# FFN stacks: attention values laid out through DRAM in five transfers a sequence, and another order of steps

### What does this kernel compute?

```python
def local_attention(q, k, v):            # 16 heads of 64, windows of 32 positions
    look = lambda t: concat([window before, window itself])
    sim = einsum('bhwie,bhwje->bhwij', bq, look(bk)) * 8.0
    attn = softmax(where(mask, -big, sim))
    return einsum('bhwij,bhwje->bhwie', attn, look(bv))

def attn_layer(x, ...):
    q, k, v = split(x @ Wqkv)
    q, k = l2norm(q) * qs, l2norm(k) * ks
    q, k = rotary(q), rotary(k)
    return local_attention(q, k, v) @ Wo

def ffn_layer(x, ...):
    a, gate = split(layernorm(x) @ W1 + b1)
    return a * gelu(gate) @ W2 + b2

def stack(x):                            # 6 layers
    for i in range(6):
        x = attn_layer(shift_tokens(x), ...) + x
        x = ffn_layer(shift_tokens(x), ...) + x
    return x

x = x + 0.5 * stack(layernorm(x))
x = x + recurrence(layernorm(x))         # 1024 steps, not touched by the change
x = x + 0.5 * stack(layernorm(x))
```

### What does the change do?

The last window is no longer carried by itself. `save` writes all of a block's values to a DRAM tensor that holds every position of the sequence behind a window of zeros, and `win` reads them back in four transfers: the windows before and the windows themselves, for each half of the heads. `tail` and `edge` are gone. SyncE's own order of the two goes through a semaphore of its own. All five lists of steps are new: among others `turn` and the norms move from one turn ahead to two, and `pv` from one ahead to none. The division of the softmax stays on GpSimd.

```diff
--- before.py
+++ after.py
@@ -39,31 +39,31 @@
 
 
 PE_ORDER = [
-    ("wo", 0, 0), ("turn_k", 0, 1), ("cent", 0, 0), ("turn_q", 0, 1), ("var", 0, 0), ("turn_k", 1, 1),
-    ("score", 0, 1), ("turn_q", 1, 1), ("bc", 0, 0), ("k", 0, 2), ("score", 1, 1), ("q", 0, 2), ("up", 0, 0),
-    ("q", 1, 2), ("k", 1, 2), ("up", 1, 0), ("pturn", 0, 1), ("pv", 0, 1), ("up", 2, 0), ("pturn", 1, 1),
-    ("v", 1, 2), ("pv", 1, 1), ("v", 0, 2), ("down", 0, 0)]
+    ("k", 1, 2), ("k", 0, 2), ("pv", 0, 0), ("pturn", 1, 0), ("q", 0, 2), ("pv", 1, 0), ("q", 1, 2),
+    ("wo", 0, 0), ("score", 0, 1), ("cent", 0, 0), ("v", 0, 2), ("var", 0, 0), ("score", 1, 1),
+    ("turn_k", 0, 2), ("v", 1, 2), ("bc", 0, 0), ("turn_q", 0, 2), ("up", 0, 0), ("up", 1, 0),
+    ("turn_q", 1, 2), ("turn_k", 1, 2), ("up", 2, 0), ("pturn", 0, 1), ("down", 0, 0)]
 ACT_ORDER = [
-    ("oout", 1, 0), ("xcopy", 0, 2), ("vout", 0, 1), ("vout", 1, 1), ("tout_k", 0, 1), ("csq", 0, 0),
-    ("tout_q", 0, 1), ("tout_k", 1, 1), ("diag", 0, 0), ("tout_q", 1, 1), ("sq_k", 0, 2), ("exp", 0, 1),
-    ("sq_q", 0, 2), ("sq_q", 1, 2), ("exp", 1, 1), ("gelu", 0, 0), ("pout", 0, 1), ("sq_k", 1, 2),
-    ("oout", 0, 1), ("gelu", 1, 0), ("gelu", 2, 0), ("pout", 1, 1)]
+    ("xcopy", 0, 2), ("pout", 0, 0), ("sq_k", 1, 2), ("sq_k", 0, 2), ("oout", 0, 0), ("pout", 1, 0),
+    ("sq_q", 0, 2), ("oout", 1, 0), ("sq_q", 1, 2), ("csq", 0, 0), ("vout", 0, 2), ("exp", 0, 1),
+    ("tout_k", 0, 2), ("diag", 0, 0), ("vout", 1, 2), ("exp", 1, 1), ("tout_q", 0, 2), ("gelu", 0, 0),
+    ("gelu", 1, 0), ("tout_q", 1, 2), ("gelu", 2, 0), ("tout_k", 1, 2)]
 DVE_ORDER = [
-    ("res", 0, 0), ("eps", 0, 0), ("max", 0, 1), ("xn", 0, 0), ("rot_k", 0, 2), ("max", 1, 1), ("psum", 0, 1),
-    ("rot_q", 0, 2), ("rot_q", 1, 2), ("psum", 1, 1), ("g", 0, 0), ("rot_k", 1, 2), ("sum_k", 0, 2),
-    ("sum_q", 1, 2), ("sum_q", 0, 2), ("g", 1, 0), ("sum_k", 1, 2), ("g", 2, 0), ("chain", 0, 2),
+    ("rot_k", 1, 2), ("rot_k", 0, 2), ("sum_k", 0, 2), ("sum_k", 1, 2), ("sum_q", 0, 2), ("rot_q", 0, 2),
+    ("sum_q", 1, 2), ("chain", 0, 2), ("res", 0, 0), ("max", 0, 1), ("rot_q", 1, 2), ("eps", 0, 0),
+    ("max", 1, 1), ("xn", 0, 0), ("psum", 0, 1), ("psum", 1, 1), ("g", 0, 0), ("g", 1, 0), ("g", 2, 0),
     ("xres", 0, 0)]
 POOL_ORDER = [
-    ("add_q", 0, 1), ("add_q", 1, 1), ("add_k", 1, 1), ("nrm_k", 0, 1), ("nrm_q", 0, 1), ("nrm_k", 1, 1),
-    ("nrm_q", 1, 1), ("pow", 0, 0), ("rtab", 0, 2), ("prob", 0, 1), ("add_k", 0, 2), ("prob", 1, 1)]
+    ("rtab", 0, 2), ("add_k", 0, 2), ("add_q", 0, 2), ("add_k", 1, 2), ("nrm_k", 1, 2), ("nrm_k", 0, 2),
+    ("nrm_q", 0, 2), ("pow", 0, 0), ("add_q", 1, 2), ("nrm_q", 1, 2), ("prob", 0, 1), ("prob", 1, 1)]
 SP_ORDER = [
-    ("edge", 1, 1), ("win", 1, 1), ("edge", 0, 1), ("tail", 1, 1), ("tail", 0, 1), ("win", 0, 1)]
+    ("win", 0, 0), ("save", 0, 1), ("win", 1, 0), ("save", 1, 1)]
 
 AHEAD = {(name, b): ahead for order in (PE_ORDER, ACT_ORDER, DVE_ORDER, POOL_ORDER, SP_ORDER) for name, b, ahead in order}
 DEEP = max(AHEAD.values())
 
 PER = {"q": 2, "k": 2, "v": 2, "sq_q": 2, "sq_k": 2, "rot_q": 2, "rot_k": 2, "turn_q": 2, "turn_k": 2, "tout_q": 2,
-       "tout_k": 2, "vout": 2, "pturn": 2, "pout": 2, "tail": 16, "edge": 32, "win": 224}
+       "tout_k": 2, "vout": 2, "pturn": 2, "pout": 2, "save": 16, "win": 64}
 
 EMPTIES = {"q": ("rot_q",), "k": ("rot_k",), "v": ("vout",), "turn_q": ("tout_q",),
            "turn_k": ("tout_k",), "pturn": ("pout",)}
@@ -218,6 +218,7 @@
         dve = sem("dve")
         tail_copied = [sem(f"tail_copied{b}") for b in range(B)]
         apart = sem("apart")
+        apart_sp = sem("apart_sp")
         tail_zeroed = sem("tail_zeroed")
         x_normed = sem("x_normed")
         x_turned = sem("x_turned")
@@ -282,7 +283,7 @@
                 eng.wait_ge(fin, 2 * ph + 1)
 
         kq_dram = nc.dram_tensor("kq_dram", [2, 4, T, GR, RN], F32, kind="Internal").ap()
-        tail_dram = nc.dram_tensor("tail_dram", [B, WIN, 2, INNER // 2], F32, kind="Internal").ap()
+        v_dram = nc.dram_tensor("v_dram", [B, WIN + T, 2, INNER // 2], F32, kind="Internal").ap()
         R_ITERS = T // UNROLL
         HALVES = UNROLL // BLOCK
         PAIRS_N = UNROLL // PAIR
@@ -318,29 +319,27 @@
                 for t, vec in enumerate((q_scale, k_scale)):
                     put(scales[:, at, t, :], vec[ly, :].partition_broadcast(P))
 
-            def tail(ph, i, b):
+            def save(ph, i, b):
 
                 await_(sp, "vout", b, ph, i)
-                await_(sp, "edge", b, ph, i)
-                sp.dma_start(tail_dram[b], v_al[P - WIN:P, b, :, :]).then_inc(done["tail", b], 16)
-
-            def edge(ph, i, b):
+                sp.sem_inc(apart_sp, 1)
+                await_(sp, "win", b, ph, i - 1)
+                sp.sem_inc(apart_sp, 1)
+                sp.dma_start(v_dram[b, bass.ds(i % POS * P + WIN, P)], v_al[:, b, :, :]).then_inc(done["save", b], 16)
+
+            def win(ph, i, b):
+
+                await_(sp, "save", b, ph, i)
+                sp.sem_inc(apart_sp, 1)
                 await_(sp, "pv", b, ph, i - 1)
-                await_(sp, "tail", b, ph, i - 1)
-                for e in range(2):
-                    sp.dma_start(v_win[e * DH:e * DH + WIN, b, 0, :], tail_dram[b, :, e, :]).then_inc(done["edge", b], 16)
-
-            def win(ph, i, b):
-                await_(sp, "vout", b, ph, i)
-                await_(sp, "pv", b, ph, i - 1)
-                for w in range(P // WIN):
+                sp.sem_inc(apart_sp, 1)
+                for own in range(2):
+                    rows = v_dram[b, bass.ds(i % POS * P + own * WIN, P)].rearrange("(w j) e c -> e j w c", j=WIN)
                     for e in range(2):
-                        src = v_al[w * WIN:(w + 1) * WIN, b, e, :]
-                        sp.dma_start(v_win[e * DH + WIN:(e + 1) * DH, b, w, :], src).then_inc(done["win", b], 16)
-                        if w + 1 < P // WIN:
-                            sp.dma_start(v_win[e * DH:e * DH + WIN, b, w + 1, :], src).then_inc(done["win", b], 16)
-
-            steps = {"tail": tail, "edge": edge, "win": win}
+                        at = e * DH + own * WIN
+                        sp.dma_start(v_win[at:at + WIN, b, :, :], rows[e]).then_inc(done["win", b], 16)
+
+            steps = {"save": save, "win": win}
 
             for b in range(B):
                 sp.dma_start(x_in[:, b::B, :], x[b].rearrange("(s t) d -> t s d", t=P)).then_inc(in_x, 16)
@@ -393,7 +392,7 @@
                 else:
                     sp.wait_ge(consts, CONSTS)
                     for b in range(B):
-                        sp.dma_start(tail_dram[b], v_al[P - WIN:P, b, :, :]).then_inc(tail_zeroed, 16)
+                        sp.dma_start(v_dram[b, 0:WIN], v_al[P - WIN:P, b, :, :]).then_inc(tail_zeroed, 16)
                     sp.wait_ge(tail_zeroed, 16 * B)
                 for name, b, i in prologue(SP_ORDER):
                     steps[name](ph, i, b)
@@ -595,8 +594,6 @@
 
             def pv(ph, i, b, n, half):
                 await_(pe, "win", b, ph, i)
-                await_(pe, "edge", b, ph, i)
-
                 if b == 0:
                     await_(pe, "max", 1, ph, i)
                 else:
@@ -796,8 +793,7 @@
                                    ).then_inc(done[f"sq_{name}", b], 1)
 
             def vout(ph, i, b, half, n):
-                await_(act, "tail", b, ph, i - 1)
-                await_(act, "win", b, ph, i - 1)
+                await_(act, "save", b, ph, i - 1)
                 for c in range(2):
                     await_(act, "v", b, ph, i, c + 1)
                     copy(v_al[:, b, c, :], bank_of("v", b, ph, i, n, c)[:, :]).then_inc(done["vout", b], 1)
```

### What does the profiler show before the change?

How to read it: one execution, slowest core, us unless ns; L and a number is a source line. 1 busy time by engine, 2 the same in 40 slices (tenths; PEclk the granted TensorE clock), 3 DMA queues, 4 the chain that set the end, 5 groups by cost and what they waited for, 6 DMA issues and landing times.

```text
span 5666.0 us, 199661 instructions
## 1 busy us (share of the span) xinstructions
PE 4420.7 (78%) x63995; PEld 2953.9 (52%) x63995; DVE 4496.4 (79%) x18096; ACT 3637.5 (64%) x8082; POOL 2753.8 (49%) x3233
## 2 busy tenths in 40 slices
PE   6998989898989835555555555579989898989898
PEld 4666666666656513333333333346666666656565
DVE  5777768676777749999999999967777676777777
ACT  4665656555656528888888888746556565556565
POOL 4555555565655503333333333345565555655554
PEclk8999999999999965555555555589999999999999
DMA  3232232323232221111111111122322323232222
GB/s 93 64 79 59 65 76 62 80 58 81 60 78 64 53 43 42 46 46 43 44 46 46 42 46 46 38 58 63 80 61 62 79 60 82 59 79 63 74 66 57
DMA packets 254776, 346.13 MB, mean 61 GB/s; under 512 B 104123, under 2 KB 127505, under 8 KB 252885
## 3 DMA queue, kind: packets, MB, share of 16 engines
q1 hardware_dynamic: 254676, 344.66, 23.8%
HBM read 133.37 MB, written 31.20 MB: 29 GB/s over the span
## 4 chain that ended last, share of the span: by engine, by line
DVE 28%; PE 16%; issue 9%; POOL 3%; SPq 2%; ACT 2%; DVEq 2%; DMA 0%; POOLq 0%; ACTq 0%
DVE arena L1124 14%; PE rings L548 5%; DVE arena L1131 5%; DVE arena L982 2%; PE psX L579 2%; POOL arena L440 2%; PE psX L611 2%; PE rings L559 2%; DVE arena L990 2%; PE psM L654 1%; PE psM L628 1%; POOL arena L500 1%; SPq L339 1%; DVE arena L1007 1%; DVEq L1123 1%
## 5 line engine op out<-in xcount | busy, mean ns | idle before, releaser
L898 ACT ACTIVATE arena<-arena 128x32 f32<-128x32 f32 x4096 | 1318.7, 322 | 271.1 <-DVE arena L1131 250.4
L548 PE MATMUL rings<-wqkv,arena 128*128 (+1 forms) x2400 | 1209.4, 621 | 187.0 <-DVE arena L982 175.5
L982 DVE TENSOR_TENSOR arena<-rings,rope_tab 128x512 f32<-128x512 f32 x1600 | 984.4, 682 | 105.4 <-ACT arena L795 85.2
L432 POOL TENSOR_TENSOR arena<-arena 128x512 f32<-128x512 f32 x788 | 975.2, 1272 | 66.7 <-DVE arena L982 66.7
L445 POOL TENSOR_TENSOR arena<-arena 128x1024 f32<-128x1024 f32 x196 | 372.8, 1902 | 1212.2 <-DVE arena L1015 1212.2
L440 POOL TENSOR_TENSOR arena<-arena 128x1024 f32<-128x1024 f32 x392 | 733.2, 1902 | 366.0 <-DVE arena L955 366.0
L500 POOL TENSOR_TENSOR arena<-arena 128x128 f32<-128x128 f32 x1024 | 440.9, 431 | 646.8 <-ACT arena L898 637.0
L548 PEld LDWEIGHTS rings<-wqkv,arena 128*128 128x128 f32 x2400 | 422.6, 193 | 627.2 <-issue 509.0
L774 ACT ACTIVATE arena<-rings 128x512 f32<-128x512 f32 x815 | 453.0, 602 | 386.9 <-PE rings L591 234.3
L795 ACT ACTIVATE arena<-rings 128x512 f32<-128x512 f32 x800 | 466.9, 598 | 344.1 <-PE rings L548 341.6
L711 PE MATMUL rings<-arena 4*128 (+1 forms) x516 | 312.9, 708 | 394.8 <-DMA arena<-kq_dram 384.4
(11 more groups left out here) (130 smaller groups left out, 7657.9 us busy)
## 6 DMA issues: line engine op xcount, KB each, us to landing
arena<-v_al SPq DMA_DIRECT2D x2744, 64.0 KB
arena<-kq_dram SPq DMA_DIRECT2D x516, 128.0 KB, 2.5
tail_dram<-v_al SPq DMA_DIRECT2D x198, 128.0 KB, 1.9
arena<-tail_dram SPq DMA_DIRECT2D x392, 64.0 KB, 2.0
wqkv<-in_ffn_Wqkv SPq DMA_DIRECT2D x13, 1536.0 KB
wo<-in_ffn_Wo SPq DMA_DIRECT2D x52, 128.0 KB
w<-in_ffn_W SPq DMA_DIRECT2D x13, 341.0 KB
kq_dram<-arena SPq DMA_DIRECT2D x64, 64.0 KB, 2.0
```

Of the source, the lines that this page charges most:

```text
L432: ins = pool.tensor_tensor(dst[:, :, a:a + h], dst[:, :, a:a + h], src[:, :, h - a:DH - a], ALU.add)
L548: pe.matmul(bank if name != "v" else bank.rearrange("p (k d) -> p k d", d=DH), xs[:, b, :], w, start=True, stop=True).then_inc(done[name, ...
L898: act.activation(hist[:, s, g, 0:RN], arg[:, g, :], ACT.Tanh, scale=betas[:, s // BLOCK, 0, s % BLOCK, g:g + 1]).then_inc(state, 1)
L982: ins = dv.tensor_tensor(dst[:, b, at:at + BANK].rearrange("p (h d) -> p h d", d=DH), src, tab, ALU.mult)
```

### How long did it take before?

| | before |
|---|---|
| median of three runs | 5672.86 us (5663.7 to 5673.88) |
| profiled execution, its time / span | 5667.8 us / 5666.0 us |
| TensorE (PE) busy | 4420.7 us, 78% |
| VectorE (DVE) busy | 4496.4 us, 79% |
| ScalarE (ACT) busy | 3637.5 us, 64% |
| GpSimd (POOL) busy | 2753.8 us, 49% |
| one projection matmul, L548 | 621 ns mean, 4 to a step |
| one rotary product, L982 | 682 ns, 4 to a step |
| square L795 / copy out of a bank L774 | 598 / 602 ns, 2 to a step |
| add L432 / norm L440 / division L445 on GpSimd | 1272 / 1902 / 1902 ns |
| score's maximum L1007, sum of squares L990 | 1220, 1208 ns |
| TensorE's waits, 4000 to 4800 us: for VectorE emptying a bank (L548) | 34.3 us, 20 times |
| the same stretch: for the value transfers (L611, pv) | 17.9 us, 3 times |

### Did it help?

Run time went up by 5.1%.

The median of four runs rose from 5673.37 to 5958.23 us: ratio 1.0506, 95% interval 1.0488 to 1.0524. The profiled execution has a span of 5956.3 us against 5666.0 us.

The account below looks back on a forecast made before the run. TensorE was taken to set the pace in the FFN stacks. Replayed turns added 48 us and starts about 10; less than half was taken, giving 5695 us, 8 in 10 between 5575 and 5795.

Parts of the forecast that it names:

- the place of the new wait: In a turn of the new order, TensorE's cent was put to wait about 1.3 us behind the chain and res.
- The replay of a turn: One position-loop turn in the new order, replayed from measured durations: 38.1 us, 0.5 us more than now.
- I take less than half of it.: Cut of the replay's +48 us over 96 turns, as the replay is no better than 1 us a turn.
- the uncut sum: Over the launch, +48 us from 96 replayed turns and about 10 us from the layers' starts, before any cut.
- The layers' starts: First win behind the next layer's weight issues: 10 us stall against 9.4 us now; starts add about 10 us.
- No gain there: DRAM round at a layer's start: estimated stall of 10 us against the 9.4 us it costs now, so no gain.
- The way to the other side: Depth of two turns hides handoffs better: turn 36.8 us, 96 x 0.8 us saved, about 5596 us; faster 0.38.

### Why was the prediction wrong?

The forecast was slower, by 22 us; it came out slower by 285 us, outside the range. The direction was right, and so was the place of the new wait; its size was not, and the parts below say why.

**The main cause.** The new order alone makes the loss: with the new order and the old seventeen transfers the kernel takes 5865.6 us, with the old order and the new DRAM round 5547.0 us, against 5672.9 us before and 5958.2 us with both. (Both together lose more than the order alone because the order leaves the new window reads no time at a layer's start, 56.57 us against 46.23 with the old transfers; more on the starts below.) In the new order VectorE runs the norm chain, the serial steps for the reciprocal roots of the sums of squares, between the last of these sums and the residual that the layer norm needs, and `cent`, TensorE's first product of the layer norm, waits for that residual, 3.8 us in every ordinary turn. GpSimd draws the chain out: two of its operations take 1.18 and 1.20 us in place of 0.20 us, because each ends only as the GpSimd addition beside it ends. With two GpSimd steps swapped, so that two additions fewer run beside the chain, and nothing else changed, both were back at 0.20 us, the wait at 1.8 us, the ordinary turn at 37.95 in place of 40.28 us and the kernel at 5747.3 us; what it still takes over the 5672.9 us of before is mostly the layers' starts (55.64 against 49.03 us, ten times). The Trainium skill, SBUF — State Buffer, section "SBUF: two separate sides", calls the port pair that VectorE shares with GpSimd an exclusive lock that one instruction holds to its end, for VectorE operations that run in a two-port mode or, against a GpSimd instruction that reads SBUF, have two inputs there; by that rule such an operation waits for the addition's end, and the three ends at 4056.55, 4057.77 and 4059.00 us of one turn beside additions of 1.23 us agree, while a TENSOR_REDUCE beside the same additions took its usual 1.22 us. In which mode the held operations, of one input each, ran is shown by no run here.

**The replay of a turn (38.1 us; measured 40.28 us).** This is the step that failed. It gave `cent` a wait of 1.3 us; the trace has 3.8 us, and these 2.5 us are more than the 2.2 us that were missing in all. The replay put "the chain" in with durations measured before, when only the first of its operations met GpSimd and the next took 0.20 us, and it names no GpSimd work beside the chain. That VectorE's operations can be held until a GpSimd addition ends was put at nothing, though the row of the first one before, 1.17 us for an operation like its neighbours of 0.20 us, already showed it. The other terms came out differently too, and in part against each other. The waits that it gave to `up`, `pturn` and `down`, about 1 us, and to `bc`, 0.8 us, hardly came: the trace has 0.3 us a turn at `down` and 1.2 us for `up` in 800 us. It had no term for the clock: after the wait TensorE works 4 us at 0.58, and the projection takes 3.15 us in the mean in place of 1.9 us. And it had the table load as ScalarE's work late in the turn, while in every other layer it stands ahead of the copy that frees a bank for the first projection, where TensorE waits 1.4 us.

**Is it the clock?** Only to a small part. With a score done twice in the wait (5967.3 us), the clock stayed up in 58 of the 84 ordinary turns, and these take 40.30 us, those where it fell 40.44. `bc`, a later product of the layer norm, comes 1.6 us sooner after `cent` where it stayed, but then another operation of VectorE runs beside a GpSimd norm, takes up to 1.9 us in place of 0.36, and `up`, the first product of the feed-forward part, waits for it: from `cent` to `up` it is 10.28 us there and 10.65 us in the change as it stands, so some 0.4 us of a turn may be the clock's. With the projection moved ahead of `cent` (5942.5 us) the low clock lay over other work, and the turn took 40.12 us. The turn shrank by 2.3 us only where the chain itself became shorter.

**"I take less than half of it."** The forecast cut its own +48 us because a replay is uncertain by 1 us a turn. The uncertainty was real (it was 2.2 us), but it asked for a wider range, not for a smaller number. Even the uncut sum, 48 and 10 us, is a fifth of the measured 285 us.

**The layers' starts (no gain, about 10 us in all; measured +75 us, of which 51 us belong to the start and the rest to the order of any turn).** That the weight issues stand ahead of the window reads, and that `pv` comes too soon after them, was right: issuing the weights behind the reads took starts from 56.57 to 44.14 us and the kernel to 5829.9 us. The size was short for two reasons. A landing of 2 us was assumed, as the small transfers of before had; the reads of 256 KB land 4.6 us after issue in the median and 5.5 us behind the weights, so that the first `pv` waits 13.4 us and not 10. And the reads of the second sequence wait for the landing of the first, as `save` stands between them, which gives a second wait of 1.8 us.

**"No gain there" of the DRAM round.** It holds in the new order only. With the old order the round is worth 126 us, 85 of them at the starts, which fall from 49.03 to 40.49 us; TensorE's wait for the value transfers there, 17.9 us at three starts before, is gone. That this comes of the twelve transfers fewer a sequence, which SyncE issued behind the weights at 0.59 us each, fits these rows but was not tested apart.

**The way to the other side** was a turn of 36.8 us by deeper overlap. The depth of two turns did take away the waits of projections for VectorE (34.3 us in 800 us before), but the order put the chain in their place. It was not far off for the order as such: with the two GpSimd steps swapped, a turn takes 37.06 us in every other layer, below the 37.84 us of before, and 38.84 us in the layers where the table load stands in the way.

### What carries over to other kernels?

A step of 0.2 us on one engine can last as long as an instruction of another engine beside it, here 1.2 us. Before a list of steps is reordered, look which operations of a serial chain will run beside which long ones of GpSimd, and try the order of the long ones first, as it is the cheapest to change. If a turn's length is a dependent chain through several engines, giving the waiting engine more work or other work gains little; a piece taken out of the chain gains about its length. Read a change in a loop over all of its turns and not from one: one turn of the run with the doubled score showed the clock falling, and most of the others did not. And a change of two parts is best timed as each part with the old other: here one part was a gain of 2.3% hidden under a loss of 3.3%.

### What was not expected of the hardware?

TensorE's granted clock can fall behind short waits, and doesn't always. With the score done twice the wait ahead of `cent` was 1.85 to 1.88 us in nearly every ordinary turn; behind it the clock fell in 26 of 84 (in one of them it was 0.98 for 1.4 us of work and then 0.52 for 3.5 us) and stayed in 58, as the length of the projection there tells: 1.88 us at the full clock, 2.8 to 3.6 us in the 26. With the GpSimd steps swapped the wait was 1.80 to 1.82 us, and the clock fell in 2 of 84; with 3.8 us, in the change as it stands, it fell in 83 of 84. So the wait's length alone doesn't tell whether the clock falls. And two operations of 64 elements a partition, 0.195 us each alone, were held to 1.2 us one after the other, once for each of two additions that followed one another without a gap.
